# One transpose for the negated row maxima of a query group, and a new split order for chunks 5 and 6, in a fused attention and convolution kernel

### Which function is being tuned?

```python
def _L0_conv_ref(x, wq, bq, wk, bk, wv, bv):
    b, c, h, w = x.shape                       # 4, 256, 64, 64
    n = h * w
    xf = x.reshape(b, c, n)
    q = jnp.einsum('oc,bcn->bon', wq, xf) + bq[None, :, None]   # 32 channels
    k = jnp.einsum('oc,bcn->bon', wk, xf) + bk[None, :, None]
    v = jnp.einsum('oc,bcn->bon', wv, xf) + bv[None, :, None]   # 256 channels
    scores = jnp.einsum('bdi,bdj->bij', q, k)
    attn = jax.nn.softmax(scores, axis=-1)
    out = jnp.einsum('bcj,bij->bci', v, attn)
    return out.reshape(b, c, h, w) + x
...
x = _L0_conv_ref(x, ...)
x = _L1_conv_ref(x, ...)   # convolutions, spectral branch, channel attention
```

### What does the change do?

The negated maxima of the four query tiles of a group are written to four neighbouring columns of `maxcol`, 96 to 99, instead of columns 32 apart. TensorE transposes `maxcol` once instead of four times, so the four rows of maxima land in partitions 96 to 99 of bank 6. One VectorE multiply spreads them: it reads these rows four times over and multiplies them by columns of the identity, so that partition 96+t holds the maxima of query tile t in that tile's 128 columns and zero in the others. It takes the place of two copies of 256 columns. The numbers that semaphores are counted by follow, with one tenant less per group.

In the projection stage ScalarE and GpSimd split chunk 5 ahead of chunk 6 (before: 6 ahead of 5), and in chunk 1 VectorE makes the low part of the first value half ahead of the pair maxima of chunk 0.

```diff
--- before.py
+++ after.py
@@ -91,8 +91,8 @@
 NK = K_BIAS + 11
 
 
-M_PER_GROUP = NT + 2 + 2
-M_PER_IMAGE = 2 + (NCH - 1) * M_PER_GROUP + 2
+M_PER_GROUP = NT + 1 + 2
+M_PER_IMAGE = 1 + (NCH - 1) * M_PER_GROUP + 2
 PAIRS = NCH * QT // 2
 MAX_TILES = 24
 MAX_AT = [(t - 1) * NT // MAX_TILES - (t - 2) * NT // MAX_TILES if 1 < t <= MAX_TILES + 1 else 0 for t in range(NT)]
@@ -120,7 +120,7 @@
         qmax = sb("qmax", CHUNK, F32R)
         sel = sb("sel", P, F32R)
         bias_qk = sb("bias_qk", GW, F32R)
-        maxcol = sb("maxcol", P + 32 * (QT - 1))
+        maxcol = sb("maxcol", P)
         mx = sb("mx", QT * NCH)
         rden = sb("rden", QT)
         bscaled = sb("bscaled", 5)
@@ -141,7 +141,7 @@
         QL, QL_NO = NCH + 2, [2 * min(n, 2) + max(n - 2, 0) for n in range(NCH + 1)]
         moved = lambda b, n: 32 * (b * (1, 1, 2, 2)[n % 4] + (n // 4 + 1 if n % 4 > 1 else 1))
         QH, QH_NO = 2 * NCH + 2, [3 * min(n, 2) + 2 * max(n - 2, 0) for n in range(NCH + 1)]
-        XS_NO = {n: i + 1 for i, n in enumerate((2, 3, 4, 6, 5, 7))}
+        XS_NO = {n: i + 1 for i, n in enumerate((2, 3, 4, 5, 6, 7))}
         onorm = stage[:, 0:QT * C].rearrange("p (t c) -> p t c", c=C)
         mx_t = mx[:, :].rearrange("p (t c) -> p t c", c=NCH)
         ident = cst[:, K_ID:K_ID + P]
@@ -513,11 +513,8 @@
             def maxima_rows(n, m):
 
                 pe.wait_ge(negmax, n + 1)
-                for h in range(2):
-                    pe.wait_ge(m_free, m + h + 1)
-                    for i in range(2):
-                        last = pe.transpose(ps[:, 6 + h, i * P:(i + 1) * P], maxcol[:, 32 * (2 * h + i):32 * (2 * h + i) + P], ident)
-                    last.then_inc(m_ready, 1)
+                pe.wait_ge(m_free, m + 1)
+                pe.transpose(ps[:, 6, 0:P], maxcol[:, :], ident).then_inc(m_ready, 1)
 
             def weigh(t, n, values=None):
 
@@ -544,7 +541,7 @@
 
                 n = b * NCH + g
                 n0 = n * NT
-                m0 = b * M_PER_IMAGE + 2 + g * M_PER_GROUP
+                m0 = b * M_PER_IMAGE + 1 + g * M_PER_GROUP
                 i = 0
                 for t in range(1, NT):
                     if not last_group:
@@ -559,13 +556,13 @@
                         scores(g, t + 2, n0)
                     elif not last_group:
                         if t + 2 == NT:
-                            pe.wait_ge(m_free, m0 + NT + 2 + 2)
+                            pe.wait_ge(m_free, m0 + NT + 1 + 2)
                         scores(g + 1, t + 2 - NT, n0 + NT)
                     weigh(t, n)
                 if not last_group:
                     scores(g + 1, 2, n0 + NT)
                     weigh(0, n + 1)
-                m1 = m0 + (0 if last_group else NT + 2)
+                m1 = m0 + (0 if last_group else NT + 1)
                 for c in range(CT):
                     pe.wait_ge(m_free, m1 + c + 1)
                 for qt in range(QT):
@@ -720,7 +717,7 @@
                 values_free(b, NCH - 3, 1)
                 project_v(NCH - 1, 2, 3)
                 pe.wait_ge(ones_set, b * 3 + 3)
-                pe.wait_ge(m_free, b * M_PER_IMAGE + 2 + 2)
+                pe.wait_ge(m_free, b * M_PER_IMAGE + 1 + 2)
                 for t in range(2):
                     scores(0, t, b * (NCH * NT))
                 project_v(NCH - 1, 3, 3)
@@ -862,11 +859,11 @@
 
                 if n:
                     next_x(b, n + 1)
+                if n == NCH - 4:
+                    next_x(b, NCH - 2)
                 qk_rows(b, n)
                 for v in range(2):
                     value_rows(b, n, v, 2 + v)
-                if n == 3:
-                    next_x(b, NCH - 2)
 
             def projected_last(b):
 
@@ -1157,10 +1154,12 @@
                 if n > 1:
                     first_maxima(b, n - 1, 0)
                 qk_rows_lo(b, n)
+                if n == 1:
+                    value_rows_lo(b, n, 0, 2)
                 if n:
                     for p in range(0 if n == 1 else 1, QT // 2):
                         first_maxima(b, n - 1, p)
-                for v in range(2):
+                for v in range(1 if n == 1 else 0, 2):
                     value_rows_lo(b, n, v, 2 + v)
 
             def projected_last(b):
@@ -1179,16 +1178,17 @@
                         first_maxima(b, n, p)
 
             def minus_maxima():
-                dve.tensor_reduce(maxcol[:, 96:96 + 32 * (QT - 1) + 1:32], mx_t, AX.X, ALU.max, negate=True).then_inc(negmax, 1)
+                dve.tensor_reduce(maxcol[:, 96:96 + QT], mx_t, AX.X, ALU.max, negate=True).then_inc(negmax, 1)
 
             def maxima_rows(group, m):
-                for h in range(2):
-                    dve.wait_ge(m_ready, m + h + 1)
-                    dve.tensor_copy(q_st[96:128, bass.ds(group * CHUNK + h * 256, 256)], ps[96:128, 6 + h, 0:256]).then_inc(m_free, 1)
+                dve.wait_ge(m_ready, m + 1)
+                dve.tensor_tensor(q_st[96:128, bass.ds(group * CHUNK, CHUNK)].rearrange("p (t q) -> p t q", t=QT),
+                                  ps[96:128, 6, 0:P].unsqueeze(1).to_broadcast([32, QT, P]),
+                                  ident[96:128, 96:96 + QT].unsqueeze(2).to_broadcast([32, QT, P]), ALU.mult).then_inc(m_free, 1)
 
             def attend(b, g, last_group):
                 n = b * NCH + g
-                m0 = b * M_PER_IMAGE + 2 + g * M_PER_GROUP
+                m0 = b * M_PER_IMAGE + 1 + g * M_PER_GROUP
                 i = 0
                 for t in range(1, NT):
                     if not last_group:
@@ -1550,7 +1550,7 @@
 
             def next_queries(b, g):
 
-                pool.wait_ge(m_ready, b * M_PER_IMAGE + (g - 1) * M_PER_GROUP)
+                pool.wait_ge(m_ready, b * M_PER_IMAGE + (g - 1) * M_PER_GROUP - 1)
                 apart(pool)
                 pool.tensor_copy(qmax[0:96, :], f(q_st)[0:96, bass.ds(g * CHUNK, CHUNK)]).then_inc(qmax_in, 1)
```

### Where does the old version spend its time?

One profiled execution on the slowest core, in us unless ns is written; L12 is line 12 of the kernel. 1 busy time (PEld: TensorE's weight loads), 2 busy tenths in 40 slices (PEclk: granted clock), 3 DMA queues, 4 the chain that ended last, 5 costly groups with the idle time before them and its releaser, 6 DMA issues.

```text
span 2837.9 us, 55484 instructions
## 1 busy us (share of the span) xinstructions
PE 2815.1 (99%) x20404; PEld 2643.4 (93%) x20404; DVE 2067.2 (73%) x3490; ACT 1533.6 (54%) x2751; POOL 539.8 (19%) x743
## 2 busy tenths in 40 slices
PE   9999999999999999999999999999999999999999
PEld 8999999998899999999889999999978999999997
DVE  7777777687777777768777777766877777676677
ACT  5555555534655555553465555555346555555534
POOL 4443002260300000236020000113502000011350
PEclk9999999999999999999999999999999999999999
DMA  3100000101200000010120000001012000000101
GB/s 110 66 12 4 0 0 0 57 2 39 92 1 0 0 0 0 0 58 1 50 81 1 0 0 0 0 0 58 1 64 67 1 0 0 0 0 0 58 1 60
DMA packets 25048, 62.86 MB, mean 22 GB/s; under 512 B 2658, under 2 KB 4964, under 8 KB 23652
## 3 DMA queue, kind: packets, MB, share of 16 engines
q1 hardware_dynamic: 24932, 61.29, 6.3%
HBM read 37.36 MB, written 20.77 MB: 20 GB/s over the span
## 4 chain that ended last, share of the span: by engine, by line
PE 91%; DVE 5%; ACT 2%; POOL 1%; issue 1%; DMA 0%; SPq 0%; DVEq 0%
PE ps L535 17%; PE ps L537 17%; PE ps L536 17%; PE ps L378 8%; PE ps L385 7%; PE ps L366 7%; PE ps L368 7%; PE ps L367 7%; DVE mx L1128 1%; PE ps L577 1%; PE ps L372 1%; PE ps L519 1%; ACT qk L852 0%; DVE qk L1151 0%; DMA image<-x 0%
## 5 line engine op out<-in xcount | busy, mean ns | idle before, releaser
L535 PE MATMUL ps<-vhi,ring 128*128 128x258 f32 x4096 | 1157.4, 283 | 0.3
L1099 DVE TENSOR_TENSOR ring<-ps,ring 128x512 fp32r<-128x512 f32 x1084 | 739.5, 682 | 570.9 <-ACT ps L954 556.5
L537 PE MATMUL ps<-vhi,ring 128*128 128x258 f32 x4096 | 1154.3, 282 | 0.0
L536 PE MATMUL ps<-vlo,ring 128*128 128x256 f32 x4096 | 1150.1, 281 | 0.0
L953 ACT ACTIVATE ring<-ps 128x512 fp32r<-128x512 f32 x1024 | 612.5, 598 | 815.7 <-PE ps L378 815.7
L536 PEld LDWEIGHTS ps<-vlo,ring 128*128 128x128 f32 x4096 | 772.4, 189 | 44.6
L535 PEld LDWEIGHTS ps<-vhi,ring 128*128 128x128 f32 x4096 | 773.4, 189 | 35.9 <-DVE stage L1214 6.1
L537 PEld LDWEIGHTS ps<-vhi,ring 128*128 128x128 f32 x4096 | 773.3, 189 | 0.0
L954 ACT ACTIVATE ps<-ps 128x512 f32<-128x512 f32 x1024 | 608.3, 594 | 0.0
L1123 DVE TENSOR_REDUCE mx<-ps 128x1 f32<-128x512 f32 x896 | 590.9, 680 | 0.0
L378 PE MATMUL ps<-qk 128*128 (+1 forms) x1024 | 410.3, 401 | 1.1 <-DVE ring L1099 1.1
(11 more groups left out here) (250 smaller groups left out, 3857.2 us busy)
## 6 DMA issues: line engine op xcount, KB each, us to landing
image<-x SPq DMA_DIRECT2D x32, 512.0 KB, 4.6
out<-stage SPq DMA_DIRECT2D x64, 256.0 KB, 2.5
vhi<-d_store SPq DMA_DIRECT2D x4, 1952.0 KB, 7.5
vlo<-d_store SPq DMA_DIRECT2D x4, 1952.0 KB, 12.7
qk<-qk SPq DMA_DIRECT2D x48, 64.0 KB, 1.9
stage<-weights SPq DMA_DIRECT2D x4, 488.0 KB, 3.4
d_store<-whi SPq DMA_DIRECT2D x1, 1952.0 KB, 8.3
d_store<-wlo SPq DMA_DIRECT2D x1, 1952.0 KB, 12.3
```

The costliest lines, as they stand in the source:

```text
L535: pe.matmul(ps[:, qt, 0:VC], hi, vhi_t[:, t, :], start=(t == 0), stop=False)
L536: pe.matmul(ps[:, qt, 0:C], hi, vlo_t[:, t, :], start=False, stop=False)
L537: last = pe.matmul(ps[:, qt, 0:VC], lo, vhi_t[:, t, :], start=False, stop=(t == NT - 1))
L1099: return dve.tensor_tensor(o, a, f(b_), ALU.subtract)
```

### How long did it take before?

| | |
|---|---|
| time, median of 3 runs | 2840.89 us (2840.07 to 2840.91) |
| the profiled execution: its own time | 2839.71 us |
| its span in the trace | 2837.9 us |
| TensorE matmul busy (PE) | 2815.1 us, 99% |
| TensorE weight load busy (PEld, overlaps PE) | 2643.4 us, 93% |
| VectorE busy (DVE) | 2067.2 us, 73% |
| ScalarE busy (ACT) | 1533.6 us, 54% |
| GpSimd busy (POOL) | 539.8 us, 19% |
| chain that ended last | PE 91%, DVE 5%, ACT 2%, POOL 1%, issue 1% |

### Faster or slower?

Change in run time: -0.44%.

| | before | changed |
|---|---|---|
| time, median of 5 runs each | 2840.73 us | 2827.91 us (2827.72 to 2829.22) |
| ratio to before, 95% interval | | 0.9956 [0.9945, 0.9967] |
| the profiled execution: its time, its span | 2839.71, 2837.9 us | 2829.22, 2827.4 us |
| TensorE matmul busy | 2815.1 us | 2803.7 us (99%) |
| VectorE busy | 2067.2 us | 2066.1 us (73%) |

The change takes 12.8 us off. The profiled execution of the changed kernel is the slowest of its five runs, so the two traces are only 10.5 us apart.

What follows compares the result with a forecast made beforehand. The prediction took TensorE, busy for 99% of the span, to bound the kernel. Transposes 9.2 us plus reordering 4 us made 13.2 us, so 2840.9 would become 2827.7 us; it predicted 2828 us, range 2824.5 to 2832.

Steps and rivals of the forecast that it cites:

- TensorE is the bound, so what leaves its stream leaves the time: Attention groups: three of four transposes go, about 0.11 us each, saving 0.33 us in each of 28 groups, 9.2 us.
- No gain at the four image starts: Start of each image: nothing counted for removed transposes, since TensorE goes on to wait for the last value part's split.
- The multiply costs about 0.7 us and is off the path: VectorE in each group: one multiply over 32x512 replaces two copies of together 0.78 us, with 0.61 us idle after it.
- The rival: Multiply of some 2.2 us holds the next probabilities: about 0.8 us more per group, near 2850 us; slower given 0.02.
- Chunk 5 split ahead of chunk 6 ends a wait of 0.5 us: Projection stage: chunk 5's data come 2.4 us sooner, ending TensorE's 0.50 us wait per image; chunk 6 still in time.
- ScalarE, idle for 0.48 us before its next piece, limits the gain: Projection stage: chunk 5's gain is limited by ScalarE's idle time of only 0.48 us before the following evacuation.
- The value part ahead of the pair maxima ends another wait of 0.5 us: Projection stage: VectorE splits the value part before 2.36 us of pair maxima, ending a 0.50 us TensorE wait per image.
- the order: Projection stage: the reordering ends two waits per image, together about 1.0 us per image, 4 us in all.
- the sum of 13.2 us: Whole kernel: 9.2 us from the transposes plus 4 us from the reordering, 0.46% less time.
- The failed term: Projection stage: the value part split ahead of the pair maxima, to end a 0.50 us TensorE wait per image.

### Why was the prediction right, and where one of its steps missed?

The main cause of the outcome is TensorE time: three of four transposes per query group left a stream that has no gaps. The kernel went from 2840.7 to 2827.9 us. With the single transpose and its multiply alone it took 9.6 us less than before (ratio 0.9965 [0.9953, 0.9978]), with the new order alone 3.0 us less (0.9989 [0.9980, 0.9999]).

- **TensorE is the bound, so what leaves its stream leaves the time.** Right. The four transposes added 0.44 us to the chain of waits, the one that is left adds 0.11 us. The attention stage of an image has seven such places and got 2.2 us shorter in all four images, 0.32 us each, where 0.33 us was forecast; 28 places make 8.9 us, forecast 9.2 us. When four transposes were put back and everything else was kept, the time rose to 2838.3 us and attention lost 2.3 us an image.
- **No gain at the four image starts.** Right, but for less than 0.1 us an image. There TensorE goes on to wait for the split of the last value part in either case: a wait of 0.25 us is listed at each image start of the changed kernel, where the kernel before had none of 0.15 us or more for that part and spent the time on transposes. The kernel with the transposes alone changed gained 0.00 to 0.08 us over a whole projection stage, image start included.
- **The multiply costs about 0.7 us and is off the path.** Right. It took 0.70 us, VectorE still idled 0.36 us before its next piece, and TensorE had no wait there. The same multiply next to four transposes gained nothing in attention. The rival was a multiply slow enough to hold the next probabilities; it would have had to take more than the 0.78 us of the two copies and the 0.61 us of idle time behind them, 1.39 us together.
- **Chunk 5 split ahead of chunk 6 ends a wait of 0.5 us, and ScalarE, idle for 0.48 us before its next piece, limits the gain.** Right in its mechanism and slightly low. The four waits for GpSimd are gone, and none has come at chunk 6. TensorE gained 0.77 us at that place, more than the 0.50 us that the profile gives as idle. Idle time is counted from the end of the matmul before, but from start to start the stop was 0.90 us long, where 0.23 us is the spacing without one, and the next matmul came 0.34 us later instead of 0.23 us. ScalarE's next evacuation gained 0.57 us and then had no idle time left. The move of chunk 6's keys hangs on it, and at the scores that wait for this move TensorE gave back 0.20 to 0.22 us in images 2 to 4. The limit was there, then, and it showed one step later, as a wait for a move; the part about ScalarE is read from the traces and was not tested by a run. The new order as a whole kept 0.63 to 0.70 us in each of the four images.
- **The value part ahead of the pair maxima ends another wait of 0.5 us.** This step failed. The wait did end, and TensorE gained 0.76 us at that place (0.18 us of it had gone just ahead, at scores that wait for a bank of pair maxima). But I followed only the wait that the profile showed and not what VectorE owed next. The pair maxima were not removed, only put behind, so VectorE made the key rows of chunk 2 no sooner, and the DMA that moves them to their partitions was issued no sooner. TensorE stopped for this move instead, which took back 0.48 us in image 2. With this exchange alone the time was 2840.28 against 2840.39 us (0.9999 [0.9990, 1.0009]); three images kept 0.03 to 0.11 us of their projection stage, and image 2 lost 0.59 us. When VectorE, in the changed kernel, also made the key rows of chunk 2 ahead of one piece of pair maxima, about 1.1 us sooner, the wait went, and the projection stage was 0.46 to 0.49 us shorter than in the changed kernel in images 1, 2 and 4 and 1.09 us in image 3.

So the order was worth 3.0 us where I had put 4: of two halves of about 0.5 us an image, that of chunk 5 kept 0.57 us and that of the value part about 0.1 us. That the sum of 13.2 us came so near the measured 12.8 us is partly luck. The failed term was small, about 2 us of the sum, and the other terms came out slightly above their forecasts by the times: 9.6 us for the transposes, where 9.2 us had been put.

What stays open: the times give 9.6 us for the transposes and the matched matmuls 8.9 us. The medians of the kernel before from different sets of runs lie up to 0.9 us apart (2839.95 to 2840.89 us), more than that difference, so it is not explained further. The order of chunks 5 and 6 was not timed without the value part; its share, 2.9 us by the times, is the order's 3.0 us less the value part's 0.1 us, and by stage it is less, about 0.57 us an image. Why image 2 of the kernel with the value part alone lost 0.59 us, at a move of keys that TensorE waited 1.0 us for, was not tested.

### What carries over to other kernels?

Where the critical engine has no gaps, count its instructions on the chain and ask which of them do the same work twice: several small transposes into different places can be one transpose and a masked copy on an engine that idles. Price them by the spacing in the chain of waits (0.11 us here), not by the duration of one instruction (0.27 us), which overlaps with its neighbours.

Where a gain is to come from a new order on an off-path engine, the work put behind is owed to someone. List the next consumer of each piece that gets later or stays where it is, a DMA included, and see how much slack it has before counting the wait that ends.

### What did the runs show of the hardware?

- **A small move inside SBUF became the limit.** A move of 64 KB from `qk` to `qk` landed 1.9 us after its issue in the usual case, and TensorE resumed 0.24 us after that. The Trainium skill, DMA: Bandwidth & Descriptors, section on the anatomy of one DMA (the path issued by GpSimd), gives a fixed cost of about 2.0 us plus the bytes at 436 GB/s; by that, an estimate, 64 KB take 2.15 us. These moves were issued by SyncE and took slightly less, 1.9 us. In the third image of the changed kernel the same move took 2.6 us, next to loads of `x` of 512 KB each. From its issue at 1430.84 us that makes 1433.44 us, and the score matmul started 0.24 us later:

```profile
1430.84 0.51 SPq L301 DMA_DIRECT2D qk<-qk  x1
...
1433.68 0.70 PE L392 MATMUL ps<-qk,qmax 96*128 96x512 f32 x2 [0.95 <-ACT qk L849]
```

- **The releaser in this line is inferred.** It names ScalarE, whose instruction of the next chunk happened to end then. The semaphores of this matmul ask only for the rows of the chunk before, for their move and for a bank of pair maxima that VectorE had read by 1430.0 us, and the landing fits. The wait of 0.95 us there is why this image kept only 0.08 us of its projection gain.
- **Transposes did not cost TensorE its clock.** The granted clock was 1.000, the level of 2.4 GHz, over the whole span with one transpose between matmuls in the changed kernel and with four in the kernel before. One took 272 ns by itself, of which the chain shows 0.11 us. The Trainium skill, TensorE: Matmul & The Clock Gate, section on the PE-mode transpose, gives about 275 ns in a kernel's context for 128x128 in bf16; these fp32 transposes of the same size agree with it.
